# Differential attention scored twice: a pass for the row maxima, then transposed scores whose exponentials go straight into column-tiled output products

## The chip, the core and the metric

The kernel runs on one core of a Trainium2 chip. The metric is the device time of one launch in microseconds (us). The engines in the rows are PE (TensorE: matrix products, with PEld for the loading of its weights), DVE (VectorE), ACT (ScalarE), POOL (GpSimd) and SP (which issues DMA).

## The reference

One block of four layers on x of 4 x 256 tokens x 256 features, each with a layer norm before it and a residual sum after it: gated linear attention, a mixture of 64 experts, differential attention, and a mixture of experts again. The change lies in the differential attention, with 16 heads (H) of which each has two queries and two keys of 8 elements (HD) and one value of 16:

```python
s1 = jnp.einsum('bthd,bshd->bhts', q1, k1) * scale
p1 = jax.nn.softmax(s1, axis=-1)
o1 = jnp.einsum('bhts,bshd->bthd', p1, v)
s2 = jnp.einsum('bthd,bshd->bhts', q2, k2) * scale
p2 = jax.nn.softmax(s2, axis=-1)
o2 = jnp.einsum('bhts,bshd->bthd', p2, v)
```

The output of a head is o1 minus lambda times o2, normed over its 16 elements, weighed by gamma and projected by Wo.

## The kernel before

The four layers run one after the other, each as one block in which every engine has a stream of instructions written out by hand; semaphores order them. Inside `differential_attention` there are three parts. First the norm, the projections of q, k and v and the rotation of q and k, by tiles of 128 tokens. Then the heads: 4 batches of 16 heads, one after the other, 64 in all. Then the norm of the outputs, the projection by Wo, and the residual sum. The first experts of the next layer are loaded by SP meanwhile.

For the scores q and k are kept in two parts each (`split`: the upper bits of a float32 and the rest, made on DVE by `split_upper` and on POOL by `split_lower`), so that one product with 32 rows, in the type float32r, gives a score of full precision. `split_turn` transposes the parts of four (query, key) pairs at a time, and ACT copies them to `splitT`; such a pair stands in one of four groups of 32 partitions. There are 32 pairs and so 8 such groups to a batch.

One head goes through the engines like this. PE: `scores_of` makes 4 products of 128 queries x 256 keys into a PSUM tile `p_s` of two banks (L1336), with the queries on the partitions; there are two tiles, one for even and one for odd heads. DVE: `max_of` takes the maximum over the keys (L1548). ACT: `exps_of` makes 4 exponentials of 128x256, each with the maximum as bias and with the sum over the row added up beside it (L1449). DVE: `ratio_of` and `mix_of` turn the two softmaxes of a head into one matrix of weights, p1 + ratio * p2 (L1557, L1559, L1569). PE: `turn_mix` transposes it in 4 pieces to `p_t` (L1347). ACT: `copy_mix` copies it to `mixT` (L1458). PE: `values_of` multiplies it by the values, 2 products with 32 columns (L1360), where a padded copy of the values on POOL (`v_pad`, L1247) puts two heads into 32 columns. Once to a batch the outputs are copied, transposed back (`turn_outputs`, L1373), divided (`outputs_of`) and squared.

Each engine runs 1 to 2 heads beside the others: PE makes the scores of head h + 2, transposes head h - 1 and multiplies head h - 2 in one turn of its loop. The order of calls in `sequence` of each engine fixes this. The transposes for the next batch lie in the second half of a batch on PE and ACT. `p_w` is the PSUM bank in which they and the outputs of a batch land.

A float32 product leaves two matmul records in the trace, one behind the other (L1360: 128 calls, 256 records); a float32r product (L1336) and a transpose (L1347, L1304) leave one.

## Time and profile before

| | us |
|---|---|
| median of 3 runs | 908.69 (908.38 to 914.09) |
| profiled execution, time | 914.59 |
| profiled execution, span of its instructions | 912.8 |
| busy in the span: PE / DVE / ACT / POOL | 694.1 / 575.7 / 386.2 / 328.0 |
| the 64 heads (first score to last exponential) | 449.4 to 650.2, 200.8 |

The profiled execution took 5.9 us more than the median, and 1.8 us of its time lie outside its span. Sections of the span are read by windows, in us from its start. The row of the page that begins with PEclk cuts the span into 40 slices of 22.8 us; its digit is the clock that PE was granted, in tenths of full speed (9 is 90% or more). Full speed is 2.4 GHz, and the other level is 1.2 GHz. A busy PE is not a PE at its peak, since matmuls overlap and their ends are modelled.

### The profile page before, as it was taken

Reading aid. Unit: us, or ns where it says so; the run is one execution under the profiler, and the core shown is the slowest. Engines: PE = TensorE matmul, PEld = TensorE weight load, DVE = VectorE, ACT = ScalarE, POOL = GpSimd, SP = SyncE. Lnnn points to the kernel's source line nnn. Section 1 sums busy time; section 2 is a strip of 40 time slices with the busy share of each in tenths; the row PEclk is TensorE's granted clock in tenths of the full one; section 3 lists DMA queues with packets and bytes.
Section 4 is the critical chain, followed back from the end, with each engine's and each line's share of the span. In section 5 each row is a group of like instructions: output and inputs, shape, how many; then the busy total and the mean of one; then the engine's idle time right before and its main releaser. Section 6 shows DMA issues by size and latency. Waiting matters only on the chain. (4 is left out here: it accounts for less than half of the span.)

```text
span 912.8 us, 15581 instructions
## 1 busy us (share of the span) xinstructions
PE 694.1 (76%) x3996; PEld 496.3 (54%) x3996; DVE 575.7 (63%) x1493; ACT 386.2 (42%) x1170; POOL 328.0 (36%) x325
## 2 busy tenths in 40 slices
PE   4799997759898897107899797989575998888720
PEld 2355666648787776105545353544264886777620
DVE  4566674566465553385498989887656564555428
ACT  2545443213333333103469698896622333333310
POOL 2001000036777777302220202000003577777740
PEclk9999998759899999658859889795975999999985
DMA  9990000136897843659950000000012588784347
GB/s 304 309 361 8 0 1 1 50 89 194 242 293 227 264 148 118 234 205 268 344 192 2 0 1 0 0 1 1 0 50 75 170 271 254 243 271 150 119 178 302
DMA packets 130097, 135.56 MB, mean 149 GB/s; under 512 B 10777, under 2 KB 117290, under 8 KB 128003
## 3 DMA queue, kind: packets, MB, share of 16 engines
q1 hardware_dynamic: 115714, 93.84, 32.6%
q0 software_dynamic: 14336, 41.17, 14.5%
q8 instruction: 20, 0.33, 0.2%
q14 instruction: 27, 0.21, 0.1%
HBM read 98.02 MB, written 37.75 MB: 149 GB/s over the span
## 5 line engine op out<-in xcount | busy, mean ns | idle before, releaser
L835 POOL DMA_INDIRECT moe_xg<-xn_rows,moe_row x128 | 140.5, 1098 | 129.8 <-issue 73.2
L913 PE MATMUL moe_bank<-all_ring,moe_xgT 128*128 (+1 forms) x512 | 151.7, 422 | 0.0
L842 POOL DMA_INDIRECT y_rows<-moe_y,moe_y_row x128 | 135.0, 1054 | 39.8 <-issue 31.1
L1449 ACT ACTIVATE diff_prob<-diff_p_s,diff_neg_max 128x256 f32<-128x256 f32 x256 | 121.6, 542 | 1.3 <-DVE diff_neg_max L1548 1.3
L996 ACT ACTIVATE moe_y<-moe_bank,moe_weight 128x256 f32<-128x256 f32 x128 | 60.6, 474 | 139.3 <-DMA y_rows<-moe_y,moe_y_row 130.8
L1103 DVE TENSOR_TENSOR moe_h<-moe_act_g,moe_bank 128x128 f32<-128x128 f32 x128 | 36.8, 288 | 115.1 <-ACT moe_act_g L983 114.9
L913 PEld LDWEIGHTS moe_bank<-all_ring,moe_xgT 128*128 128x128 f32 x512 | 96.7, 210 | 8.1
L894 PEld LDWEIGHTS moe_bank<-all_cb,moe_hot 128*128 128x128 bf16 x1024 | 78.9, 162 | 19.6 <-DVE moe_hot L1071 18.9
L894 PE MATMUL moe_bank<-all_cb,moe_hot 128*128 128x2 bf16 x1024 | 77.8, 197 | 15.0 <-DVE moe_hot L1071 14.3
L1071 DVE TENSOR_TENSOR moe_hot<-all_cb,moe_pos 128x1024 bf16<-128x1024 bf16 x128 | 87.8, 690 | 0.8
L928 PE MATMUL moe_bank<-all_ring,moe_hT 128*128 (+1 forms) x256 | 80.5, 397 | 9.5 <-ACT moe_hT L989 9.5
L1096 DVE TENSOR_SCALAR moe_xgT<-moe_bank 128x256 f32<-128x256 f32 x128 | 54.1, 423 | 50.0 <-PE moe_bank L903 49.6
L1360 PE MATMUL diff_p_o<-diff_mixT,diff_v_pad 128*32 128x256 f32 x256 | 81.7, 450 | 5.2 <-ACT diff_mixT L1458 5.0
L903 PE MATMUL moe_bank<-all_cf,moe_xg 128*128 128x128 f32 x256 | 55.0, 299 | 35.3 <-DMA moe_xg<-xn_rows,moe_row 35.2
L1548 DVE TENSOR_REDUCE diff_neg_max<-diff_p_s 128x4 f32<-128x1024 f32 x64 | 77.9, 1218 | 4.5 <-PE diff_p_s L1336 4.2
L983 ACT ACTIVATE moe_act_g<-moe_bank 128x128 f32<-128x128 f32 x128 | 35.3, 276 | 87.5 <-PE moe_bank L913 87.3
L1449 ACT ACTIVATION_READ_ACCUMULATOR diff_prob<-diff_p_s,diff_neg_max 128x1 f32 x256 | 69.5, 276 | 0.0
L1569 DVE SCALAR_TENSOR_TENSOR diff_mix<-diff_prob,diff_ratio 128x256 f32<-128x256 f32 x128 | 67.5, 568 | 2.3 <-PE diff_p_t L1347 0.2
L366 PE MATMUL gla_pa<-gla_xnT,gla_wqk_head 128*128 128x512 f32 x128 | 60.1, 613 | 7.3 <-DVE gla_ks L626 5.5
L903 PEld LDWEIGHTS moe_bank<-all_cf,moe_xg 128*128 128x128 f32 x256 | 32.6, 151 | 55.1 <-DMA moe_xg<-xn_rows,moe_row 47.2
L1347 PE MATMUL diff_p_t<-all_cf,diff_mix 128*128 128x128 f32 x256 | 51.6, 335 | 13.1 <-DVE diff_mix L1569 12.9
L928 PEld LDWEIGHTS moe_bank<-all_ring,moe_hT 128*128 128x128 f32 x256 | 49.3, 198 | 22.3 <-issue 8.8
(214 smaller groups left out, 1094.3 us busy)
## 6 DMA issues: line engine op xcount, KB each, us to landing
all_ring<-in_L_ffn_w_gate_dram SPq DMA_DIRECT2D x128, 128.0 KB
all_ring<-in_L_ffn_w_up_dram SPq DMA_DIRECT2D x128, 128.0 KB
all_ring<-in_L_ffn_w_down_dram SPq DMA_DIRECT2D x32, 512.0 KB
y_rows<-all_zero SPq DMA_DIRECT2D x2, 8192.0 KB, 26.4
all_ring<-y_rows SPq DMA_DIRECT2D x16, 1024.0 KB, 11.9
xn_rows<-moe_xn SPq DMA_DIRECT2D x2, 1024.0 KB, 5.3
moe_xg<-xn_rows,moe_row POOLq DMA_INDIRECT x128, 3.6
y_rows<-moe_y,moe_y_row POOLq DMA_INDIRECT x128
```

The costliest lines, as they stand in the source:

```text
L835: pool.indirect_dma_start(xg[k + j][:, :], None, table[:, :], bass.IndirectOffsetOnAxis(ap=row[k // FIN][:, j:j + 1], axis=0), bounds_chec ...
L842: pool.indirect_dma_start(g.y_rows[:, :], bass.IndirectOffsetOnAxis(ap=y_row[k][:, 0:1], axis=0), y[k % NY][:, :], None, bounds_check=TOK ...
L894: last = pe.matmul(p_tab[:, (k % FIN) * 2:(k % FIN) * 2 + 2], hot[k % 2][:, :, n], g.numbers[:, n, :], start=(n == 0), stop=(n == NT - 1))
L903: last = pe.transpose(p_x[k % 2][:, c * P:(c + 1) * P], xg[k][:, c * P:(c + 1) * P], ident)
L913: last = pe.matmul(p_gu[k % 2][:, 0:2 * F], xgT[k % 2][:, c, :], g.ring[:, ds(slot, 1), c * 2 * F:(c + 1) * 2 * F].rearrange("p e f -> p ( ...
L928: pe.matmul(p_y[k % 2][:, 0:D], hT[k % 2][:, :], g.ring[:, ds(slot, 1), KD * 2 * F:WEXP].rearrange("p e d -> p (e d)"), start=True, stop=T ...
L996: act.activation(y[k % NY][:, :], p_y[k % 2][:, 0:D], ACT.Copy, scale=weight[k][:, 0:1]).then_inc(s.y_ready, 1)
L1071: dve.tensor_tensor(hot[k % 2][:, :, :], g.slot_number, pos[:, ds(e, 1), :].to_broadcast([P, CAP, NT]), ALU.is_equal).then_inc(s.hot_ready, 1)
L1360: last = pe.matmul(p_o[r:r + 32, half * SEQ:(half + 1) * SEQ], v_pad[:, c, h, :, :].rearrange("p a d -> p (a d)"), mixT[h % 2][:, c, :, :] ...
L1449: act.activation(prob[h % 2][:, t, i, :], p_s[h % 2][:, i, t, :], ACT.Exp, bias=neg_max[h % 2][:, 2 * i + t:2 * i + t + 1], accum_out=sums ...
L1548: dve.tensor_reduce(neg_max[h % 2][:, :], p_s[h % 2].rearrange("p a b s -> p (a b) s"), AX_X, ALU.max, negate=True).then_inc(s.max_ready, 1)
L1569: last = dve.scalar_tensor_tensor(mix[h % 2][:, t, :], prob[h % 2][:, t, 1, :], ratio[h % 2][:, t:t + 1], prob[h % 2][:, t, 0, :], ALU.mul ...
```

## The change

The weights p1 + ratio * p2 are no longer formed. Every (query, key) pair of a head (a unit; 32 to a batch, 128 in all) is scored twice. In the first pass (`scores`, into `p_a`) the queries stand on the partitions as before, and DVE takes only the maxima. After eight heads the negated maxima are split into two parts (`split_max`), transposed (`turn_max`) and copied to `maxT` (`copy_max`). In the second pass (`across`, into `p_b`) the keys stand on the partitions: a product gives the transposed scores, and another one with the same PSUM target, of a matrix of ones and zeros (`pick`) and `maxT`, takes off the maximum. ACT takes exponentials of 128x512 without bias and row sum. Their result is already the way the output product needs it: `values_of` makes, for two heads, 8 products of 32 columns at four column positions, once the maxima, transposes and copies of the weights are gone. A column of ones beside the 16 columns of values (`v`, 17 to a head) gives the sums. For every four heads the outputs are copied, transposed, divided and multiplied by -lambda on DVE (`outputs_of`); the two parts are added and bounded on POOL (`add_outputs`, `finish_outputs`).

A turn of the loop is here called a round: round r holds the first pass of head r of batch b and the second pass of the head 11 before it (`LAG`). So 11 rounds at the start hold a first pass alone, 53 hold both and 11 at the end a second pass alone. Both PSUM rings have three banks (`RING_OF`), one bank to a unit. Output products stand in even rounds, with the transposes for the next batch (`split_turn`) behind them, now spread over the batch; `turn_max` or `turn_outputs` stand in six of eight odd rounds. All of these go through the one bank `p_w`.

```diff
-SPLIT_STEPS = (1, 3)
+LAG = 11
+VROW = AH * (2 * HD + 1) + 15
+RING_OF = (0, 1, 2) * 5 + (1,)
+FREE_AT = tuple(next(d for d in range(1, 17) if RING_OF[(k - d) % 16] == RING_OF[k]) for k in range(16))
...
+        neg_max = [m.sb(f"neg_max{k}", [P, 2, 4, 4]) for k in range(2)]
+        max_parts = m.sb("max_parts", [P, 2, 4, 16, 2])
+        maxT = [m.sb(f"maxT{k}", [P, SEQ], F32R) for k in range(2)]
+        pick = m.sb("pick", [P, 4, P], F32R)
+        prob = [m.sb(f"prob{k}", [P, 4, 2 * SEQ]) for k in range(2)]
+        oT_now = [m.sb(f"oT_now{k}", [P, 2 * SEQ]) for k in range(2)]
+        over = m.sb("over", [P, 16])
+        part_o = [m.sb(f"part_o{k}", [P, 16, 2 * HD]) for k in range(2)]
         o_now = m.sb("o_now", [P, 2, AH, 2 * HD])
...
+        p_a = [m.ps(f"p_a{k}", [P, 512]) for k in range(3)]
+        p_b = [m.ps(f"p_b{k}", [P, 512]) for k in range(3)]
...
+                def add_outputs(b, pair):
+
+                    pool.wait_ge(s.part_ready, 4 * b + pair + 1 + 4)
+                    pool.sem_inc(s.pool_gate, 1)
+                    parts = part_o[pair % 2][:, :, :].rearrange("p (t h i) d -> p t h i d", t=2, i=2)
+                    pool.tensor_tensor(o_now[:, :, 4 * pair:4 * pair + 4, :], parts[:, :, :, 0, :], parts[:, :, :, 1, :],
+                                       ALU.add).then_inc(s.o_added, 1)
...
+                def finish_outputs(b):
...
+                    pool.tensor_scalar(sq[:, :, :], now, SQUARE_LIMIT, -SQUARE_LIMIT, ALU.min, ALU.max).then_inc(s.bound_ready, 1)
...
+                def scores(b, r, i, t):
+
+                    j = 2 * r + i
+                    q = j % GROUP * 32
+                    last = pe.matmul(p_a[RING_OF[j % 16]][:, t * SEQ:(t + 1) * SEQ], splitT[q:q + 32, 0, j // GROUP, t * P:(t + 1) * P],
+                                     splitT[q:q + 32, 1, j // GROUP, :], start=True, stop=True)
+                    if t == 1:
+                        last.then_inc(a_ready[j % GROUP], 1)
+
+                def across(b, h, i, c, shift):
+
+                    j = 2 * h + i
+                    q = j % GROUP * 32
+                    out = p_b[RING_OF[j % 16]][:, c * SEQ:(c + 1) * SEQ]
+                    if shift:
+                        last = pe.matmul(out, pick[q:q + 32, j // GROUP % 4, :], maxT[h // 8 % 2][q:q + 32, :], start=False, stop=True)
+                        if c == 1:
+                            last.then_inc(b_ready[j % GROUP], 1)
+                    else:
+                        pe.matmul(out, splitT[q:q + 32, 1, j // GROUP, c * P:(c + 1) * P], splitT[q:q + 32, 0, j // GROUP, :],
+                                  start=True, stop=False)
+
+                def free_a(b, r):
+                    if r % 2 == 0:
+                        pe.wait_ge(s.splitT_ready, NG * b + r // 2 + 1)
+                    unit = NQ * b + 2 * r + 1
+                    count = unit - FREE_AT[(2 * r + 1) % 16] + 1
+                    if not not_yet(b, count):
+                        pe.wait_ge(s.max_ready, count)
+
+                def free_b(b, h):
+                    if h % 8 == 0:
+                        pe.wait_ge(s.maxT_ready, 2 * b + h // 8 + 1)
+                    unit = NQ * b + 2 * h + 1
+                    count = unit - FREE_AT[(2 * h + 1) % 16] + 1
+                    if not not_yet(b, count):
+                        pe.wait_ge(s.exp_ready, count)
+
+                def values_of(b, group):
+
+                    pe.wait_ge(s.exp_ready, NQ * b + 4 * group + 4)
+                    if group % 2 == 0 and not not_yet(b, 4 * b + group // 2):
+                        pe.wait_ge(s.o_copied, 4 * b + group // 2)
+                    for c in range(2):
+                        for j in range(4):
+                            h = 2 * group + j // 2
+                            last = pe.matmul(p_o[32 * j:32 * j + 32, group % 2 * SEQ:(group % 2 + 1) * SEQ],
+                                             v[:, ds(2 * b + c, 1), h * (2 * HD + 1):h * (2 * HD + 1) + 32].rearrange("p n d -> p (n d)"),
+                                             prob[group % 2][:, j, c * SEQ:(c + 1) * SEQ],
+                                             start=(c == 0), stop=(c == 1), tile_position=(0, 32 * j))
+                            if c == 1:
+                                last.then_inc(pv_ready[j], 1)
+
+                def turn_max(b, half):
+                    pe.wait_ge(s.max_split, 2 * b + half + 1)
...
+                def turn_outputs(b, pair):
+
+                    pe.wait_ge(s.o_copied, 4 * b + pair + 1)
...
+                def sequence(b, first=False, last=False, end=False):
+
+                    for r in range(AH):
+                        bb, h = (b, r - LAG) if r >= LAG else (b - 1, AH + r - LAG)
+                        with_a, with_b = not end, not (first and r < LAG or end and r >= LAG)
+                        if with_a:
+                            free_a(b, r)
+                        if with_b:
+                            free_b(bb, h)
+                        if with_a:
+                            scores(b, r, 0, 0)
+                            scores(b, r, 1, 0)
+                        if with_b:
+                            across(bb, h, 0, 0, False)
+                            across(bb, h, 1, 0, False)
+                        if with_a:
+                            scores(b, r, 0, 1)
+                            scores(b, r, 1, 1)
+                        if with_b:
+                            across(bb, h, 0, 0, True)
+                            across(bb, h, 1, 0, True)
+                            across(bb, h, 0, 1, False)
+                            across(bb, h, 1, 1, False)
+                            across(bb, h, 0, 1, True)
+                            across(bb, h, 1, 1, True)
+                        if r == 14 and not end:
+                            values_of(b, 0)
+                        elif r % 2 == 0 and r <= 12 and not first:
+                            values_of(b - 1, r // 2 + 1)
...
+                            split_turn(b + 1, (r - 12) // 2, p_w)
...
+                            elif r in (4, 8):
+                                pe.wait_ge(s.part_ready, 4 * (b - 1) + r // 4 + 4)
...
+                            split_turn(b, (r + 4) // 2, p_w)
+                        elif r == 1 and not first:
...
+                            turn_max(b - 1, 1)
+                        elif r == 9 and not end:
...
+                            turn_max(b, 0)
+                        elif r % 4 == 3 and not first:
...
+                            turn_outputs(b - 1, r // 4)
...
-                scores_of(0, 1)
                 pe.wait_ge(s.v_ready, NT)
                 pe.wait_ge(s.splitT_ready, NG)
+                pe.wait_ge(s.pick_ready, 1)
...
+                def copy_max(b, half):
+                    act.wait_ge(s.max_turned, 2 * b + half + 1)
+                    act.activation(maxT[half][:, :], p_w[:, 0:SEQ], ACT.Copy).then_inc(s.maxT_ready, 1)
...
                 def exps_of(b, h):
...
+                    for i in range(2):
+                        j = 2 * h + i
+                        act.wait_ge(b_ready[j % GROUP], NG * b + j // GROUP + 1)
+                        if not (isinstance(b, int) and b == 0 and j // GROUP < 2):
+                            act.wait_ge(pv_ready[j % GROUP], NG * b + j // GROUP - 1)
+                        act.activation(prob[j // GROUP % 2][:, j % GROUP, :], p_b[RING_OF[j % 16]][:, :], ACT.Exp).then_inc(s.exp_ready, 1)
...
+                def copy_outputs(b, pair):
+                    for j in range(4):
+                        act.wait_ge(pv_ready[j], NG * b + 2 * pair + 2)
+                    if not (isinstance(b, int) and b == 0 and pair < 2):
+                        act.wait_ge(s.o_back, 4 * b + pair - 1)
+                    act.activation(oT_now[pair % 2][:, :], p_o[:, :], ACT.Copy).then_inc(s.o_copied, 1)
...
+                def sequence(b, first=False, last=False, end=False):
+                    for r in range(AH):
+                        if r in (13, 15) and not (last or end):
+                            copy_split(b + 1, (r - 13) // 2, p_w)
+                        elif r % 2 == 1 and r < 12 and not (first or end):
+                            copy_split(b, (r + 3) // 2, p_w)
+                        elif r == 2 and not first:
+                            copy_max(b - 1, 1)
+                        elif r == 10 and not end:
+                            copy_max(b, 0)
+                        if not (first and r < LAG or end and r >= LAG):
+                            exps_of(*((b, r - LAG) if r >= LAG else (b - 1, AH + r - LAG)))
+                        if r % 4 == 0 and not first:
+                            copy_outputs(b - 1, r // 4)
+                        if r == 6 and not (first or isinstance(b, int) and b == 1):
+                            squares_of(b - 2)
...
+                def max_of(b, r):
+                    for i in range(2):
+                        j = 2 * r + i
+                        dve.wait_ge(a_ready[j % GROUP], NG * b + j // GROUP + 1)
+                        if j % 16 < 2 and not not_yet(b, 2 * b + j // 16 - 1):
+                            dve.wait_ge(s.max_split, 2 * b + j // 16 - 1)
+                        dve.tensor_reduce(neg_max[j // 16][:, :, j % GROUP, j // GROUP % 4],
+                                          p_a[RING_OF[j % 16]].rearrange("p (t s) -> p t s", t=2), AX_X, ALU.max,
+                                          negate=True).then_inc(s.max_ready, 1)
...
+                def split_max(b, half):
...
+                def outputs_of(b, pair):
+
+                    n = 4 * b + pair
+                    back = p_w.rearrange("p (u d) -> p u d", d=32)
+                    dve.wait_ge(s.o_back, n + 1)
+                    dve.reciprocal(over[:, :], back[:, :, 2 * HD]).then_inc(s.over_step, 1)
...
+                    dve.tensor_tensor(part_o[pair % 2][:, :, :], back[:, :, 0:2 * HD],
+                                      over[:, :].unsqueeze(2).to_broadcast([P, 16, 2 * HD]), ALU.mult).then_inc(s.part_ready, 1)
...
+                    for r in range(AH):
+                        if r % 4 == 0:
+                            if r > 0 and not first:
+                                outputs_of(b - 1, r // 4 - 1)
...
+                        if not end:
+                            max_of(b, r)
+                        if r in (7, 15) and not end:
+                            split_max(b, r // 8)
```

PE, in the middle of a batch, one head before (`p_s` are the scores, `p_w` the transposes for the next batch, `p_o` the outputs, `p_t` the weights):

```order
L1336 MATMUL diff_p_s<-diff_splitT 128x256 x4
L1304 MATMUL diff_p_w<-all_cf,diff_split 128x128 x4
L1360 MATMUL diff_p_o<-diff_mixT,diff_v_pad 32x256 x2
L1347 MATMUL diff_p_t<-all_cf,diff_mix 128x128 x4
L1336 MATMUL diff_p_s<-diff_splitT 128x256 x4
```

The same place now, from the end of an odd round over an even round:

```order
L1426 MATMUL diff_p_w<-all_cf,diff_oT_now 128x128 x4
L1364 MATMUL diff_p_a<-diff_splitT 128x256 x2
L1379 MATMUL diff_p_b<-diff_splitT 128x256 x2
L1364 MATMUL diff_p_a<-diff_splitT 128x256 x2
L1375 MATMUL diff_p_b<-diff_maxT,diff_pick 128x256 x2
L1379 MATMUL diff_p_b<-diff_splitT 128x256 x2
L1375 MATMUL diff_p_b<-diff_maxT,diff_pick 128x256 x2
L1406 MATMUL diff_p_o<-diff_prob,diff_v 32x256 x8
L1338 MATMUL diff_p_w<-all_cf,diff_split 128x128 x4
```

The transposes of the weights are gone, 12 score products stand where 4 stood, and 8 output products follow each other in every other round where 2 stood in each.

DVE, in the first batch, a head and a split (`neg_max` are the maxima, `split` the parts of q or k), before:

```order
L1548 TENSOR_REDUCE diff_neg_max<-diff_p_s 128x4
L1557 RECIPROCAL diff_inv<-diff_sums 128x4
L1559 SCALAR_TENSOR_TENSOR diff_ratio<-diff_sums,diff_neg_lam,diff_inv 128x2
L1569 SCALAR_TENSOR_TENSOR diff_mix<-diff_prob,diff_ratio 128x256 x2
L1548 TENSOR_REDUCE diff_neg_max<-diff_p_s 128x4
L1522 TENSOR_SCALAR diff_split<-diff_qk 128x64x16
```

And now, rounds 0 to 7 of the second batch:

```order
L1660 TENSOR_REDUCE diff_neg_max<-diff_p_a 128x2 x8
L1680 RECIPROCAL diff_over<-diff_p_w 128x16
L1682 TENSOR_SCALAR diff_over<-diff_over,diff_neg_lam 128x8
L1686 TENSOR_TENSOR diff_part_o<-diff_p_w,diff_over 128x256
L1660 TENSOR_REDUCE diff_neg_max<-diff_p_a 128x2 x4
L1629 TENSOR_SCALAR diff_split<-diff_qk 128x16x16 x2
L1660 TENSOR_REDUCE diff_neg_max<-diff_p_a 128x2 x2
L1629 TENSOR_SCALAR diff_split<-diff_qk 128x32x8 x2
L1660 TENSOR_REDUCE diff_neg_max<-diff_p_a 128x2 x2
L1671 TENSOR_SCALAR diff_max_parts<-diff_neg_max 128x8x4
L1673 TENSOR_TENSOR diff_max_parts<-diff_neg_max,diff_max_parts 128x8x4
```

What stood on DVE between the exponentials and the transposes of each head is gone; two maxima of 512 elements remain for each head, and the dividing comes once in four heads.

PE, from the last projection into the first heads, before and now (`wT` and `xnT` are weights and normed input):

```order
L1322 MATMUL diff_p_w<-diff_wT,diff_xnT 128x256 x2
L1336 MATMUL diff_p_s<-diff_splitT 128x256 x12
L1347 MATMUL diff_p_t<-all_cf,diff_mix 128x128 x4
L1336 MATMUL diff_p_s<-diff_splitT 128x256 x4
L1360 MATMUL diff_p_o<-diff_mixT,diff_v_pad 32x256 x2
```

```order
L1356 MATMUL diff_p_w<-diff_wT,diff_xnT 128x256 x2
L1364 MATMUL diff_p_a<-diff_splitT 128x256 x40
L1417 MATMUL diff_p_w<-all_cf,diff_max_parts 128x128 x2
L1364 MATMUL diff_p_a<-diff_splitT 128x256 x6
L1379 MATMUL diff_p_b<-diff_splitT 128x256 x2
```

Where the first output product came after 16 scores, 46 scores of a first pass stand ahead of the second pass now.

## Rows read from the trace of the kernel before

**Rows 1.** The page: its span, and the granted clock in 40 slices.

```profile
span 912.8 us, 15581 instructions
PEclk9999998759899999658859889795975999999985
```

**Rows 2.** Stretches of the heads: busy us and count of each engine, granted clock, DMA.

```profile
449.40:650.20 200.80, 176.87 (x865) 92.08 (x864) 176.05 (x344) 165.84 (x606) 23.87 (x26) 0.82 0.10 36
454.60:478.40 23.80, 23.70 (x80) 11.69 (x80) 21.73 (x37) 15.49 (x58) 4.82 (x2) 0.50 0.62 212
484.00:503.00 19.00, 17.75 (x106) 9.75 (x106) 16.36 (x35) 19.00 (x70) 0.00 (x0) 1.00 0.01 3
571.00:581.00 10.00, 9.25 (x34) 4.90 (x35) 7.93 (x17) 6.17 (x21) 0.01 (x1) 0.51 0.00 0
```

**Rows 3.** Groups by line: busy us, mean ns; idle before, releaser.

```profile
L1449 ACT ACTIVATE diff_prob<-diff_p_s,diff_neg_max 128x256 f32<-128x256 f32 x256 | 121.6, 542 | 1.3 <-DVE diff_neg_max L1548 1.3
L1360 PE MATMUL diff_p_o<-diff_mixT,diff_v_pad 128*32 128x256 f32 x256 | 81.7, 450 | 5.2 <-ACT diff_mixT L1458 5.0
L1548 DVE TENSOR_REDUCE diff_neg_max<-diff_p_s 128x4 f32<-128x1024 f32 x64 | 77.9, 1218 | 4.5 <-PE diff_p_s L1336 4.2
L1569 DVE SCALAR_TENSOR_TENSOR diff_mix<-diff_prob,diff_ratio 128x256 f32<-128x256 f32 x128 | 67.5, 568 | 2.3 <-PE diff_p_t L1347 0.2
L1347 PE MATMUL diff_p_t<-all_cf,diff_mix 128*128 128x128 f32 x256 | 51.6, 335 | 13.1 <-DVE diff_mix L1569 12.9
```

**Rows 4.** DVE's and POOL's order of time near 560 us: start, us, engine, line.

```profile
559.80 2.38 POOL L1254 TENSOR_TENSOR diff_split<-diff_qk,diff_split 128x1024 f32<-128x1024 f32 x1 [3.39 <-DVE diff_split L1522]
559.91 2.94 DVE L1569 SCALAR_TENSOR_TENSOR diff_mix<-diff_prob,diff_ratio 128x256 f32<-128x256 f32 x2
```

**Rows 5.** PE's order of time, one head at full clock.

```profile
580.81 0.66 PE L1304 MATMUL diff_p_w<-all_cf,diff_split 128*128 128x128 f32 x4
581.40 1.05 PE L1360 MATMUL diff_p_o<-diff_mixT,diff_v_pad 128*32 128x256 f32 x4
582.38 0.66 PE L1347 MATMUL diff_p_t<-all_cf,diff_mix 128*128 128x128 f32 x4
582.97 0.50 PE L1336 MATMUL diff_p_s<-diff_splitT 32*128 32x256 f32 x4
583.40 0.33 PE L1304 MATMUL diff_p_w<-all_cf,diff_split 128*128 128x128 f32 x1
```

**Rows 6.** PE at 582.96 to 583.08: the first scores of a head.

```profile
582.97 0.39 PE L1336 MATMUL diff_p_s<-diff_splitT 32*128 32x256 f32 x2
```

**Rows 7.** PE's last output products, two heads one behind the other, in the same columns.

```profile
652.03 1.91 PE L1360 MATMUL diff_p_o<-diff_mixT,diff_v_pad 128*32 128x256 f32 x8
```

**Rows 8.** PE's order of time, one head at half clock.

```profile
575.39 1.12 PE L1347 MATMUL diff_p_t<-all_cf,diff_mix 128*128 128x128 f32 x4
576.44 0.79 PE L1336 MATMUL diff_p_s<-diff_splitT 32*128 32x256 f32 x4
577.20 1.91 PE L1360 MATMUL diff_p_o<-diff_mixT,diff_v_pad 128*32 128x256 f32 x4
579.04 0.47 PE L1347 MATMUL diff_p_t<-all_cf,diff_mix 128*128 128x128 f32 x1
```

**Rows 9.** The first scores and the first maxima, in order of time.

```profile
449.47 1.15 PE L1336 MATMUL diff_p_s<-diff_splitT 32*128 32x256 f32 x8
...
450.01 2.35 DVE L1548 TENSOR_REDUCE diff_neg_max<-diff_p_s 128x4 f32<-128x1024 f32 x2
```

**Rows 10.** Two lines by themselves: ns min/median/max, first and last start.

```profile
L1458 ACT ACTIVATE diff_mixT<-diff_p_t x64: 597/598/907, 455.8 to 652.1; 128x512 f32<-128x512 f32 x64
...
L1595 DVE TENSOR_REDUCE diff_sum_sq<-diff_sq x4: 678/678/687, 531.8 to 657.2; 128x32 f32<-128x512 f32 x4
```

**Rows 11.** The end of the heads, in order of time: last exponential, last variance.

```profile
649.43 0.49 ACT L1449 ACTIVATE diff_prob<-diff_p_s,diff_neg_max 128x256 f32<-128x256 f32 x1
...
658.05 0.17 DVE L1599 TENSOR_SCALAR diff_rms_var<-diff_sum_sq 128x32 f32<-128x32 f32 x1
```

More of the change, by code:

```diff
@@ L1205, in first_groups @@
+        a_ready = [m.sem(f"a_ready{k}") for k in range(4)]
+        b_ready = [m.sem(f"b_ready{k}") for k in range(4)]
+        pv_ready = [m.sem(f"pv_ready{k}") for k in range(4)]
         def first_groups(n):
@@ L1366, in turn_outputs @@
-                def turn_outputs(b):
-                    pe.wait_ge(s.o_copied, b + 1)
-                    if not (isinstance(b, int) and b == BATCH - 1):
-                        pe.wait_ge(s.splitT_ready, NG * (b + 2))
+                def scores(b, r, i, t):
[5 more added lines that the diff above has]
+                        last.then_inc(a_ready[j % GROUP], 1)
@@ L1425, in _ @@
             def _(act):
-                flat = [p_s[k].rearrange("p a b s -> p (a b s)") for k in range(2)]
-                banks = [flat[k][:, c * 512:(c + 1) * 512] for k in range(2) for c in range(2)]
                 norm_root(act, ln)
@@ L1442, in exps_of @@
                 def exps_of(b, h):
-                    n = AH * b + h
-                    act.wait_ge(s.max_ready, n + 1)
-                    if not (isinstance(n, int) and n < 2):
-                        act.wait_ge(s.mix_ready, n - 1)
-                    for t in range(2):
-                        for i in range(2):
-                            act.activation(prob[h % 2][:, t, i, :], p_s[h % 2][:, i, t, :], ACT.Exp,
-                                           bias=neg_max[h % 2][:, 2 * i + t:2 * i + t + 1],
-                                           accum_out=sums[:, h, t, i:i + 1]).then_inc(s.prob_ready, 1)
@@ L1665, in constants @@
     cf[:, CF + D:CF + WROW] = 2 * TOK * TOPK
+    for k in range(4):
+        cf[:, CF + WROW + k * P:CF + WROW + (k + 1) * P] = (p[:, None] % 32) // 2 == k
     cf[:, CF_ONE] = 1.0
```

392 lines of the change are left out of this document (164 added, 228 removed).

## The prediction

> **What bounds the kernel now.** The page first: the span is 912.8 us, and the clock row says where PE lost its full speed [rows 1]. The change touches nothing but the heads of the differential attention, so I read windows there [rows 2]. From the first score to the last exponential 200.8 us pass, 3.14 us for each of 64 heads. The reader is to see that no engine has much room: PE is busy 176.9, DVE 176.1 and ACT 165.8 of them. Which one ends last changes inside a batch. At 484 to 503, full clock, ACT is busy all of 19.00 us. At 571 to 581 PE has half its clock and is busy 9.25 of 10. The groups by line say what the time goes for [rows 3]: 256 exponentials on ACT, 64 maxima of 1024 elements (1.22 us) and 128 weighted sums on DVE, 256 transposes and 256 records of output products on PE. A third thing is seen in the order of time: where POOL splits (2.38 us), the two sums of a head, which read and write SBUF, take 2.94 us [rows 4]. And one stretch of 23.8 us, 454.6 to 478.4, has a clock of 0.50 throughout [rows 2].
>
> **What goes and what it leaves on DVE and ACT.** DVE loses the sums, ratios and reciprocals of every head. It keeps two maxima of 512 elements. Two maxima of 1024 together take 2.35 us, so the second adds 1.13 to the first's 1.22 [rows 3, 9]; half of that is 0.57, and 512 elements from SBUF take 0.68 [rows 10]. I take 0.66, nearer the row of the same width. With the dividing (some 0.8 us in four heads, an estimate from three steps narrower than rows 10's), the splitting and the sums of squares DVE needs some 1.8 us a head. ACT makes two exponentials of 512 columns; no row shows one, so I take the copy of 512 columns, 0.60 [rows 10] (not above 2 x 0.54, two of 256 with row sums [rows 3]). With one copy for two heads, one for four and the small ones ACT needs 1.7 us a head. Both would allow a head in 1.8 us in place of 3.14. The stalls behind POOL mostly go, since maxima read PSUM and the sums of weights no longer exist; what is left for POOL comes in smaller pieces, and ahead of nothing that a head waits for. So the question is PE.
>
> **PE, priced by starts.** I take distances from one start to the next, since they hold the change from one kind of product to the other [rows 5]: four transposes 0.59, four output records 0.98, four scores 0.43.
>
> Scores: two products on different groups of 32 partitions span 0.39, and all four of a head span 0.50 [rows 5, 6]. So a further pair adds 0.11, half of the 0.215 that one output record of the same 256 columns adds (below): the two of a pair run beside each other. A round with both passes has six pairs. First and second pass stand on different partition groups in every round (the lag of 11 is odd), so two pairs may share a step. Four steps give 0.43 + 2 x 0.11 = 0.65, six give 0.87, and six at 0.22 (half of 0.43) would give 1.3. I take 0.75, between the first two, as the 0.11 is a row.
>
> Output products: eight records in the same columns span 1.91, four span 1.05 [rows 5, 7], so records come 0.215 apart, one behind the other. Two heads now need 8 products and 16 records. One after the other that is 16 x 0.215 + 0.12 = 3.56 (0.12 is what the 0.98 holds beyond 4 x 0.215). If products at different columns run beside each other, the second record of one still stands behind its own first and ahead of the next product's first; then each product adds one step: 9 x 0.215 + 0.12 = 2.05. If all four run at once, 4 x 0.215 + 0.12 = 0.98. No row shows two column positions in a row. I take 2.05, by the nearest row, the two scores beside each other on two partition groups [rows 6].
> The Trainium skill (TensorE: Matmul & The Clock Gate, Part 3: Packing small matmuls) says that products in different column strips run concurrently, with 2.38x measured for three, and that matmuls start strictly in their order; the first agrees with the scores of rows 6, and for columns no row here shows it. By 2.38x the block would take 3.44 / 2.38 + 0.12 = 1.57, an estimate, and the kernel 877.
>
> An even round thus takes 0.75 + 2.05 + 0.59 (split transposes) = 3.4. In an odd round PE has 0.75 + 0.59 at most, but it may not run ahead: with three banks to a ring the next round waits until the first exponential of this one is done. Before, the first maximum started 0.54 after the first score, of which the second pair's start is 0.22 [rows 9]; so a reader starts 0.32 behind the last product's start. That start lies at 0.44 to 0.66; then 0.6 for the exponential and under 0.1 to hand over give 1.4 to 1.7, and I take 1.6. The ring's sixteenth place breaks its rhythm, so that four rounds of a batch wait for the second reader too: 0.3 to 0.6 each, 1.8 a batch, 6 in all. A pair of rounds is 5.0, a head 2.5.
>
> **The sum.** First 11 rounds, first pass alone: two maxima set the pace, 11 x 1.33 = 14.6, and 1.6 for splitting q, k and maxima in between (an estimate, six pieces narrower than the 0.68 of rows 10): 16.2. Then 53 rounds: 26 x 3.4 + 27 x 1.6 + 6 = 137.6. Last 11, second pass alone: six even ones 0.75 + 2.05, five odd ones 1.6, 1.2 for the ring, less 0.9 as the last exponential stands ahead of its outputs: 25. The start waits for the rotation's end and the copies: the second head's scores waited so before, and 0.65 is the half of their 1.15 [rows 9]. Clock: PE does little in the first 11 rounds, like the stretch that had 0.50 [rows 2], and will enter the full rounds at half clock, where blocks take nearly twice as long (1.84 for 0.98, 1.05 for 0.59 [rows 5, 8]). Before, it came back after stretches of dense work, so one or two pairs of rounds: 4. Together 16.2 + 137.6 + 25 + 0.65 + 4 = 183.5 against 200.8, 17 less.
>
> After the last exponential 8.3 us passed to the last variance, 649.92 to 658.22 [rows 11]. Now a block of values (2.05), a copy (0.6), transposes (0.6), three DVE steps (0.8), two of POOL (1.5, an estimate between half and all of rows 4's 2.38 for 1024 elements), square (0.6), sums (1.0) and seven hand-overs stand there: 7.9, no change that counts. The table `pick`, its copy (0.6 on ACT) and POOL's wider memsets lie under norm and projections. If that cover failed they would cost 1 us.
>
> The profiled execution would go from 914.59 to 897.6. It stood 5.9 over the median, so from the median, 908.69, I forecast 892. About 1% (9 us) is what a measurement here can tell from no change.
>
> **Rivals.** (1) Slower: the column tiles don't run beside each other, which is also the case in which the change doesn't do what it says. An output block then takes 3.56, 1.5 more in 32 even rounds: +48, 940. For it: no row shows columns side by side. Against: rows 6. It decides as soon as a block exceeds 2.7 us (0.55 x 32 is the gain of 17). (2) All four at once: 1.07 less in 32 blocks, -34, 858. A pair of rounds would be 3.9, still above DVE's and ACT's 3.5. Against it stands that a product's two records share a place and come one behind the other [rows 7]. (3) One bank `p_w` for all transposes: 14 uses a batch, each to be read by ACT or DVE before PE's next. If each round loses 0.3 us more, 53 x 0.3 = 16 eat the gain: 908. For it: PE waits in its order, with the next scores queued behind. Against: a reader has nearly a round. (4) The clock stays at half for half of the full rounds: a pair of rounds is 8.8 there, 13 x 3.8 = 50 more: 942 to 950. For it: 23.8 us in one piece at 0.50 [rows 2]. Against: denser PE work than before, without the stalls of rows 4.
>
> **How the numbers follow.** Forecast 0.45 (its own range 880 to 903, by the score steps, odd rounds and clock), rival 1 0.22, rival 2 0.15, rival 3 0.12, rival 4 0.06. The predicted time is 892. Faster by over 1%: 0.40 of the forecast's share and all of rival 2, 0.55. Within 1%: 0.05, rival 3's 0.10 and 0.01, 0.16. Slower: 0.22 + 0.06 + 0.01 = 0.29. From 855 to 943 leaves out rival 4, the upper third of rival 1 and the lower third of rival 2, some 0.19.
>
> **What would show it.** In the profile after: starts of output records of different columns (one step of 0.215 to a product, or two, or none); even rounds of 3.4 and odd ones of 1.6; maxima of 0.66 and exponentials of 0.6; granted clock 1.0 from the second batch on; first 11 rounds in 16 us; DVE and ACT idle a third of the time. Wrong would be: exponentials much over 0.6, an odd round as long as an even one, or a clock that falls in every odd round.

## The result, and the profile after

| | before | after |
|---|---|---|
| median of the runs beside each other, us | 909.26 (908.38 to 914.09) | 861.97 (858.93 to 872.52) |
| ratio | | 0.9448, 95% interval 0.9412 to 0.9484 |
| profiled execution, time, us | 914.59 | 862.23 |
| the heads, first score to last exponential, us | 200.8 | 143.6 |

One of the four runs after took 872.52 us in a slower state; it is in the median and the range above, and not in the ratio.

The kernel became 5.5% faster. The time lies inside the wide range of 855 to 943, but not inside the forecast's own 880 to 903, and the gain is 47 us and not the 17 that were forecast: it is what rival 2 gives (858), which had a chance of 0.15. The heads lost 57.2 us. The whole span lost 52.6, since 3.3 us more stood ahead of the heads and 1.3 more behind them.

The page of the kernel after, span and granted clock (before: [rows 1]):

```profile
span 860.2 us, 15933 instructions
PEclk9999999766899999975796899999756999999965
```

Windows of the heads after: us, busy us and count of PE, PEld, DVE, ACT and POOL, granted clock, DMA share, GB/s. They answer to [rows 2].

```profile
452.70:596.30 143.60, 114.78 (x1433) 73.22 (x1434) 104.77 (x219) 94.15 (x178) 30.34 (x45) 0.92 0.14 50
456.80:480.70 23.90, 15.29 (x106) 9.94 (x105) 18.06 (x35) 5.29 (x10) 5.69 (x8) 0.50 0.65 227
480.70:596.30 115.60, 97.81 (x1316) 62.19 (x1316) 83.21 (x179) 88.86 (x168) 23.39 (x36) 1.00 0.01 2
```

The reader is to see that DVE and ACT gave up 71 and 72 us of work (176.05 to 104.77, 165.84 to 94.15), and PE 62, although 12 score products stand where 4 stood. At full clock PE is busy 97.81 of 115.60; nobody else is nearer to the bound. The groups by line, where [rows 3] had 121.6 us of exponentials and 81.7 of output products:

```profile
L1660 DVE TENSOR_REDUCE diff_neg_max<-diff_p_a 128x2 f32<-128x512 f32 x128 | 82.3, 686 | 22.8 <-PE diff_p_a L1364 22.2
L1560 ACT ACTIVATE diff_prob<-diff_p_b 128x512 f32<-128x512 f32 x128 | 69.5, 595 | 24.4 <-PE diff_p_b L1375 23.5
L1406 PE MATMUL diff_p_o<-diff_prob,diff_v 128*32 128x256 f32 x512 | 35.1, 393 | 0.0
```

There are 512 output records now, twice as many as before, and they cost 35.1 us of PE's time and not 81.7. How, shows PE's order of time over an even round (from 542.57) and into the odd one behind it (from 544.83); [rows 5] showed a head of before in the same way:

```profile
542.57 0.38 PE L1364 MATMUL diff_p_a<-diff_splitT 32*128 32x256 f32 x2 [0.77 <-ACT diff_prob L1560]
542.58 0.38 PE L1379 MATMUL diff_p_b<-diff_splitT 32*128 32x256 f32 x2
542.76 0.31 PE L1364 MATMUL diff_p_a<-diff_splitT 32*128 32x256 f32 x2
...
543.03 0.28 PE L1375 MATMUL diff_p_b<-diff_maxT,diff_pick 32*128 32x256 f32 x2
543.25 1.07 PE L1406 MATMUL diff_p_o<-diff_prob,diff_v 128*32 128x256 f32 x16
544.25 0.66 PE L1338 MATMUL diff_p_w<-all_cf,diff_split 128*128 128x128 f32 x4
544.83 0.38 PE L1364 MATMUL diff_p_a<-diff_splitT 32*128 32x256 f32 x2
...
545.59 0.66 PE L1426 MATMUL diff_p_w<-all_cf,diff_oT_now 128*128 128x128 f32 x4
```

From start to start: the score block 543.25 - 542.57, 0.7; the output block 544.25 - 543.25, 1.00; the split transposes 0.58; together 2.26. In 1.00 us 16 records went through, which at one position would come 0.215 apart. A narrow window, 543.24 to 543.30, shows four of them starting together:

```profile
543.25 0.42 PE L1406 MATMUL diff_p_o<-diff_prob,diff_v 128*32 128x256 f32 x4
```

The longest waits between 452 and 597 (engine and line that wait, what for: us in total, times, longest):

```profile
ACT diff_prob L1560 <- PE diff_p_b L1375: 23.5, 36, 2.6
DVE diff_neg_max L1660 <- PE diff_p_a L1364: 22.2, 37, 2.5
...
PE diff_p_a L1364 <- ACT diff_prob L1560: 13.9, 20, 1.2
PE diff_p_a L1364 <- DVE diff_neg_max L1660: 9.5, 11, 1.5
```

ACT and DVE wait for PE in the even rounds, PE for ACT (a free bank) in the odd ones; nearly all its waits for DVE lie in the rounds with a first pass alone. Before, the exponentials waited 1.3 us in all and the maxima 4.5 [rows 3].

### The profile page after: what moved, and what is told of

It reads as the page before. It is cut to its first block and busy times, and to the rows that moved or that the text cites. A ratio compares the mean times of both kernels' runs of the same rounds, so it can differ in the third digit from the quotient of the medians.

```text
span 860.2 us, 15933 instructions
## 1 busy us (share of the span) xinstructions
PE 636.9 (74%) x4572; PEld 481.9 (56%) x4572; DVE 505.8 (59%) x1371; ACT 313.9 (36%) x743; POOL 336.4 (39%) x348
## 5 line engine op out<-in xcount | busy, mean ns | idle before, releaser
L1660 DVE TENSOR_REDUCE diff_neg_max<-diff_p_a 128x2 f32<-128x512 f32 x128 | 82.3, 686 | 22.8 <-PE diff_p_a L1364 22.2
L906 PE MATMUL moe_bank<-all_cf,moe_xg 128*128 128x128 f32 x256 | 55.0, 300 | 35.7 <-DMA moe_xg<-xn_rows,moe_row 35.4
L1560 ACT ACTIVATE diff_prob<-diff_p_b 128x512 f32<-128x512 f32 x128 | 69.5, 595 | 24.4 <-PE diff_p_b L1375 23.5
L1364 PE MATMUL diff_p_a<-diff_splitT 32*128 32x256 f32 x256 | 35.5, 355 | 24.7 <-ACT diff_prob L1560 13.9
L1140 DVE TENSOR_TENSOR all_ring<-all_ring 128x1024 f32<-128x1024 f32 (+2 forms) x48 | 37.3, 778 | 27.7 <-DMA all_ring<-y_rows 26.6
L992 ACT ACTIVATE moe_hT<-moe_bank 128x128 f32<-128x128 f32 x128 | 35.6, 278 | 26.4 <-PE moe_bank L925 26.3
L1364 PEld LDWEIGHTS diff_p_a<-diff_splitT 32*128 32x128 f32 x256 | 22.2, 205 | 38.7 <-issue 24.4
```

The source lines that it names most:

```text
L906: last = pe.transpose(p_x[k % 2][:, c * P:(c + 1) * P], xg[k][:, c * P:(c + 1) * P], ident)
L1364: last = pe.matmul(p_a[RING_OF[j % 16]][:, t * SEQ:(t + 1) * SEQ], splitT[q:q + 32, 0, j // GROUP, t * P:(t + 1) * P], splitT[q:q + 32, 1, ...
L1560: act.activation(prob[j // GROUP % 2][:, j % GROUP, :], p_b[RING_OF[j % 16]][:, :], ACT.Exp).then_inc(s.exp_ready, 1)
L1660: dve.tensor_reduce(neg_max[j // 16][:, :, j % GROUP, j // GROUP % 4], p_a[RING_OF[j % 16]].rearrange("p (t s) -> p t s", t=2), AX_X, ALU.max,
```

## The experiments

Theory A: a record of the output block waits only for records at its own column position, so that four positions take 16 records in 4 steps of 0.215. Theory B: the order of the calls fixes the steps, and the four fit together because the calls alternate the positions. Theory C: the columns do little, and the time comes from the relief of DVE and ACT. All ratios are to the kernel before, of runs on the same chip. Its median was 909.26, 911.80 and 912.68 us in the three sets of runs (the kernel after; e1 to e4; e5 to e7), so a difference of medians from two sets is good to some 3 us.

**Order of the output products** (e1).

```diff
-                    for c in range(2):
-                        for j in range(4):
+                    for j in range(4):
+                        for c in range(2):
```

> The 8 output products of a group are called column by column (both key halves of a column behind each other) instead of key half by key half; the same work and result. Theory A (products at different column positions run beside each other whatever the order of the calls): the block of 16 records keeps its 4 steps, 1.0 us, and the time stays within 1% of 862. Theory B (matmuls start strictly in the order of the calls, and the block was short only because neighbouring calls stood at different columns): a column's four records stand one behind the other and only the last lies beside the next column's first, 13 steps of 0.215, 2.9 us, 1.9 more in 32 even rounds: about 920.

Measured: 866.11 us, ratio 0.9498 (0.9458 to 0.9537). All four records of one position are now called ahead of the first of the next. Still four start together, and the block lasts as long; PE's order of time, a window over a whole block and then one of its first 0.05 us:

```profile
525.42 1.09 PE L1406 MATMUL diff_p_o<-diff_prob,diff_v 128*32 128x256 f32 x16
526.44 0.66 PE L1338 MATMUL diff_p_w<-all_cf,diff_split 128*128 128x128 f32 x4
...
525.42 0.44 PE L1406 MATMUL diff_p_o<-diff_prob,diff_v 128*32 128x256 f32 x4
```

1.02 from block to transposes, where it was 1.00. B falls: records pass others that were called ahead of them at another position. The semaphores say the same. The last record of each unit raises one (`pv_ready`), and in the order of the calls these are records 4, 8, 12 and 16; here they start 13th to 16th, at 526.09 to 526.13.

**All products at one column position** (e2): the four units write the same 32 rows of `p_o`. The loops stand in the order of e1, and four products ahead of the heads write `p_o` once.

```diff
-                    for c in range(2):
-                        for j in range(4):
+                    for j in range(4):
+                        for c in range(2):
...
-                            last = pe.matmul(p_o[32 * j:32 * j + 32, group % 2 * SEQ:(group % 2 + 1) * SEQ],
+                            last = pe.matmul(p_o[0:32, group % 2 * SEQ:(group % 2 + 1) * SEQ],
...
-                                             start=(c == 0), stop=(c == 1), tile_position=(0, 32 * j))
+                                             start=(c == 0), stop=(c == 1), tile_position=(0, 0))
...
+                for k in range(4):
+                    pe.matmul(p_o[:, k * P:(k + 1) * P], g.mask, g.mask, start=True, stop=True)
```

> All output products stand at column position 0 and write the same 32 partitions, so that 96 of the 128 rows of outputs are not computed (they hold numbers written once at the start); all instructions, copies and waits stay. If the columns side by side are what makes the block short, it takes 16 steps, 3.56 us, 2.56 more in 32 even rounds: 944, slower than the kernel before. Rival theory C (the gain comes from the work that DVE and ACT lost, and PE does not set the pace): within 10 us of 862.

Measured: 942.50 us, ratio 1.0359 (1.0309 to 1.0409). The same place in its trace:

```profile
558.24 3.64 PE L1406 MATMUL diff_p_o<-diff_prob,diff_v 128*32 128x256 f32 x16
561.81 0.66 PE L1338 MATMUL diff_p_w<-all_cf,diff_split 128*128 128x128 f32 x4
```

The block takes 3.57 us, 2.57 more than after, which makes 82 us in 32 blocks; the median is 80.5 above that of the kernel after. C falls: with DVE and ACT relieved just as much, but without the columns, the change is slower than what it replaced. What the columns alone would give, with the old work on DVE and ACT, was not run; as these two were busy 176.05 and 165.84 us in the heads [rows 2], they could not have come down to 143.6. The semaphores of this block also answer whether e1's order was undone before it reached PE: with the same loops and one position, the records that raise them start 4th, 8th, 12th and 16th (558.91, 559.77, 560.64, 561.50), as they were called.

**Two column positions** (e5): units 0 and 1, then 2 and 3, at columns 0 and 32; `p_o` is written once ahead of the heads as in e2.

```diff
-                    for c in range(2):
-                        for j in range(4):
+                    for j2 in range(2):
+                      for c in range(2):
+                        for j in (2 * j2, 2 * j2 + 1):
...
-                            last = pe.matmul(p_o[32 * j:32 * j + 32, group % 2 * SEQ:(group % 2 + 1) * SEQ],
+                            last = pe.matmul(p_o[32 * (j % 2):32 * (j % 2) + 32, group % 2 * SEQ:(group % 2 + 1) * SEQ],
...
-                                             start=(c == 0), stop=(c == 1), tile_position=(0, 32 * j))
+                                             start=(c == 0), stop=(c == 1), tile_position=(0, 32 * (j % 2)))
```

> The eight output products of an even round stand at two column positions instead of four (products 0 and 1 at columns 0 and 32, then products 2 and 3 in the same places; half of the output rows are left uncomputed). Theory A (a record waits only for the records at its own position): each position now has four products, 8 records, so the last record starts 7 x 0.215 = 1.5 us after the first and the block takes 8 x 0.215 + 0.12 = 1.84 us in place of 1.0; 32 even rounds are 0.86 longer, 27 us: about 889 us. Theory D (all products of the block share PE, up to some number at a time, whatever their position): block unchanged near 1.0 and 862 us. The prediction's own rule (one step of 0.215 for each product, so 2.05 whatever the columns) would give 896 us for this kernel, and would have given it for four columns too.

Measured: 888.96 us, ratio 0.9733 (0.9700 to 0.9766).

```profile
540.10 1.92 PE L1407 MATMUL diff_p_o<-diff_prob,diff_v 128*32 128x256 f32 x16
541.95 0.66 PE L1338 MATMUL diff_p_w<-all_cf,diff_split 128*128 128x128 f32 x4
```

1.85 us for 8 steps, against 3.57 for 16 and 1.00 for 4: that is 0.215 for each step at one position and 0.13 to 0.14 at the end, however many positions run beside each other. 0.85 more in 32 blocks is 27.2 us, and the median is 27.0 above that of the kernel after. A stands, and D, which gave 862, falls.

**First and second pass apart** (e3): the four products of the first pass are called ahead of the eight of the second.

```diff
+                            scores(b, r, 0, 1)
+                            scores(b, r, 1, 1)
                         if with_b:
                             across(bb, h, 0, 0, False)
                             across(bb, h, 1, 0, False)
-                        if with_a:
-                            scores(b, r, 0, 1)
-                            scores(b, r, 1, 1)
```

> In a round the four products of the first pass are called first and the eight of the second pass behind them, instead of in turn; same work and result. If products of both passes share steps because they stand on four different partition groups, six steps stand where four stood: 0.2 us more in 53 rounds, even ones directly and odd ones through the later exponential: 873. Rival (the two passes never shared a step): 862, no change.

Measured: 861.17 us, ratio 0.9419 (0.9358 to 0.9479): no change, and what I expected fell. The trace shows why:

```profile
541.98 0.39 PE L1364 MATMUL diff_p_a<-diff_splitT 32*128 32x256 f32 x2 [0.77 <-ACT diff_prob L1558]
541.99 0.38 PE L1379 MATMUL diff_p_b<-diff_splitT 32*128 32x256 f32 x2
542.17 0.31 PE L1364 MATMUL diff_p_a<-diff_splitT 32*128 32x256 f32 x2
```

The first products of the second pass start at 541.99, 0.18 ahead of two of the first pass that were called before them. For row groups, too, the order of the calls doesn't fix the steps. The other reading named there, that the passes never shared a step, is wrong as well: they share them in both orders.

**An even ring** (e4): the three banks of each ring are taken in turn over all units, and the breaks at the sixteenth place are gone.

```diff
...
-                    out = p_b[RING_OF[j % 16]][:, c * SEQ:(c + 1) * SEQ]
+                    out = p_b[(NQ * b + j) % 3][:, c * SEQ:(c + 1) * SEQ]
...
-                    count = unit - FREE_AT[(2 * h + 1) % 16] + 1
+                    count = unit - 3 + 1
...
```

> The three banks of each ring are taken in turn over all 128 units (the loop over batches is written out, so that the place is known), instead of beginning anew every 16 units; each round then waits for the first reader of the round before. In the profile after, the rounds where the ring breaks take 1.9 to 2.0 us where their neighbours take 1.52, four in a batch: 4 x 4 x 0.4 = 6.4 less, about 856. Rival: the bank of the transposes or DVE takes the place of that wait: 862, no change.

Measured: 854.99 us, ratio 0.9360 (0.9310 to 0.9409), 7 us less than after; the intervals of the two ratios just don't touch. In the kernel after, odd rounds take 1.52 us, or 1.9 to 2.0 where the ring breaks, as the one from 484.96:

```profile
484.96 0.38 PE L1364 MATMUL diff_p_a<-diff_splitT 32*128 32x256 f32 x2
...
486.97 0.38 PE L1364 MATMUL diff_p_a<-diff_splitT 32*128 32x256 f32 x2 [0.71 <-ACT diff_prob L1560]
...
489.23 0.38 PE L1364 MATMUL diff_p_a<-diff_splitT 32*128 32x256 f32 x2
...
490.74 0.39 PE L1364 MATMUL diff_p_a<-diff_splitT 32*128 32x256 f32 x2
```

In e4 they take 1.52 at full clock, but for two, one in each of the last two batches of a first pass, which take 2.26. There the rival came true: DVE sums the squares ahead of its maxima, and PE waits for a maximum.

```profile
536.08 0.38 PE L1364 MATMUL diff_p_a<-diff_splitT 32*128 32x256 f32 x2
...
536.54 0.68 DVE L1692 TENSOR_REDUCE diff_sum_sq<-diff_sq 128x32 f32<-128x512 f32 x1
...
537.55 2.59 DVE L1660 TENSOR_REDUCE diff_neg_max<-diff_p_a 128x2 f32<-128x512 f32 x4
...
538.34 0.38 PE L1364 MATMUL diff_p_a<-diff_splitT 32*128 32x256 f32 x2 [0.94 <-DVE diff_neg_max L1660]
```

Its profiled execution had half clock up to 494.0 and took 863.0, so only its full-clock rounds are read.

**Fewer ones on POOL** (e7, on top of e4): the ones beside the values are written where they are needed.

```diff
-                pool.memset(v[:, :, :], 1.0).then_inc(s.v_ones, 1)
+                pool.memset(v[:, :, 0:AH * (2 * HD + 1)].rearrange("p n (h d) -> p n h d", d=2 * HD + 1)[:, :, :, 2 * HD], 1.0)
+                pool.memset(v[:, :, AH * (2 * HD + 1):VROW], 1.0).then_inc(s.v_ones, 1)
```

> The even ring of the run before, and the ones on POOL written only into the columns that need them (144 columns of each token tile, no longer 2296 elements a partition). If POOL's memset of 2.0 us is what held DVE's step of the norm at 1.32 us in place of 0.34, that step is 0.34 again and the time some 0.8 us under the even ring's 855.0, about 854 us. Rival: the step is long for another reason, no change.

Measured: 853.00 us, ratio 0.9358 (0.9326 to 0.9390); 2 us from e4 is too little to tell by time. The line of DVE's norm tells it, in the kernel after and then in e7 (ns min/median/max, first and last start):

```profile
L118 DVE TENSOR_SCALAR diff_ln_var<-diff_ln_mean_var x1: 1323/1323/1323, 410.7 to 410.7; 128x8 f32<-128x8 f32 x1
```

```profile
L118 DVE TENSOR_SCALAR diff_ln_var<-diff_ln_mean_var x1: 170/170/170, 406.1 to 406.1; 128x8 f32<-128x8 f32 x1
```

The memsets that are left write 128 and 120 elements a partition, 31 to a token tile and not 144. The step takes 0.17 us and not the 0.34 of before, where a memset of 0.95 us stood beside it. In both kernels the step ended with the memset (412.03 and 412.01 after, 408.63 and 408.61 before); in e7 the memsets are over when it starts.

**PE kept busy in the first pass** (e6, on top of e7): one product more in each of the first 11 rounds, read by nobody.

```diff
+                        if first and r < LAG:
+                            pe.matmul(p_o[:, 0:384], ident, xnT[:, 0, 0:384], start=True, stop=True)
```

> As the run ahead of it, and in the first 11 rounds PE makes one more product of 128x384 per round, whose result nobody reads. If the half clock from 456.8 on comes from PE's idle time in the rounds that hold a first pass alone, the granted clock is 1.0 through the first full rounds, which then take 3.8 us a pair at once: 2 us less than in the changed kernel's trace (the 5 full rounds before 480.7), up to 6 us less where the stretch lasted to 494. So about 850 to 852 us. Rival 1: the clock falls all the same, and the time is that of the run ahead, 854. Rival 2: PE's extra 0.65 us a round comes into the path of DVE's maxima, up to 11 x 0.3 = 3 us more, 857.

Measured: 849.16 us, ratio 0.9303 (0.9271 to 0.9335), the fastest of all. Its interval still touches e7's, and its profiled execution took 851.24 us where e7's took 849.38, as its heads began 5.3 us later. So the windows must tell what the product did; of e7 the heads and its half-clock stretch, then of e6 the heads, the same time and what was left at half clock:

```profile
447.80:585.90 138.10, 115.11 (x1434) 73.52 (x1435) 104.62 (x219) 94.34 (x178) 30.37 (x45) 0.91 0.16 56
452.10:476.00 23.90, 15.91 (x116) 10.61 (x114) 17.95 (x36) 5.89 (x11) 5.70 (x8) 0.50 0.72 245
```

```profile
453.10:588.00 134.90, 119.20 (x1456) 73.49 (x1457) 104.83 (x219) 94.22 (x178) 30.36 (x45) 0.99 0.17 57
457.00:474.40 17.40, 14.31 (x107) 7.83 (x110) 16.84 (x32) 4.07 (x8) 4.22 (x6) 1.00 1.01 345
...
474.40:477.80 3.40, 3.40 (x30) 1.80 (x30) 1.60 (x4) 1.52 (x3) 1.48 (x3) 0.50 0.02 5
```

PE is busy 4.1 us more and the heads are 3.2 shorter: 3.4 us at half clock in place of 23.9. The clock fell all the same, but later and for less. The other runs agree: the mean granted clock of a whole execution is 0.886 to 0.895 in the five of e6 and 0.856 to 0.878 in the six of e7. That all of the 3.8 us between the medians comes from this isn't shown.

## Why the prediction missed

**The output block, the step that failed.** I took 2.05 because "the second record of one still stands behind its own first and ahead of the next product's first". The first half holds: at one position records come 0.215 apart (e2, e5). The second half is wrong: the next product's first record stands at another position and waits for nothing. Measured 1.00, the lower bound of 0.98; e2 gives the upper bound of 3.56 (3.57), and e5 a value between. 1.05 too much in 32 blocks is 33.6 us. In the heads alone the forecast was 182.8 and the measurement 143.6; of these 39.2 us the score blocks and odd rounds make some 5 (0.07 and 0.08 in 32 rounds each). For the profiled execution the forecast of 897.6 stood only 35.4 above its 862.23, since 4.6 us came back outside the heads and I had put 0.65 there. The reason that I set against rival 2, "a product's two records share a place and come one behind the other", was true and no reason. Rows 6 could have told it: the pair there, on different groups of partitions, ran beside each other, and nothing in it said that what is called earlier goes first. By the rule that products in different column strips run concurrently (the Trainium skill, TensorE: Matmul & The Clock Gate, Part 3: Packing small matmuls) the block would have come out lower, and the traces agree: 3.57 / 1.00 is 3.6x for four strips, 3.57 / 1.85 is 1.9x for two, beside its 2.38x for three. The rule that the Trainium skill has next to it there, that matmuls start strictly in their order, leans the way I leaned; e1 and e3 show starts ahead of earlier calls at other positions, and the measurement decides.

**Score block.** Taken 0.75, measured 0.7; two passes share steps, as taken, though not for the order of the calls (e3).

**Odd rounds.** Taken 1.6, measured 1.52, set by the ring as described: PE waits for ACT's exponential. The ring's breaks cost 0.4 to 0.5 in four odd rounds of a batch, inside the 0.3 to 0.6; taking them away was worth 7 us where I had 6.

**DVE and ACT.** Maxima taken 0.66, measured 0.686; exponentials 0.60, measured 0.595. Both are idle for about a quarter to a third of the heads (104.77 and 94.15 of 143.60).

**First pass and clock.** Taken 16.2 for the first 11 rounds, and 4 for the clock, put into the full rounds. From the first score to the first product of the second pass it took 17.85, in PE's order of time 452.71 to 470.56:

```profile
452.71 0.50 PE L1364 MATMUL diff_p_a<-diff_splitT 32*128 32x256 f32 x4 [0.58 <-DVE diff_turn L1644]
...
470.56 0.58 PE L1379 MATMUL diff_p_b<-diff_splitT 32*128 32x256 f32 x2
```

With an even ring it was 17.04 (e7, 447.80 to 464.84), and with the clock held as well 16.06 (e6, 453.08 to 469.14). So the work was sized well. Some 0.8 is the ring's break, for which I had put nothing into the first pass, and 1.0 is the clock's price there, where maxima wait for slower scores. The first full rounds came in gaps of 2.0, 2.2 and 2.0 at half clock, in the kernel after as in e7, where e6 has 1.52 three times: 1.7 us. With the 1.0 of the first pass the clock cost 2.7, or 3.2 by the heads of e7 and e6, and I had 4.

The stretch that I compared it to was misread. At 454.6 to 478.4, with a clock of 0.50, PE was busy 23.70 of 23.80 us [rows 2]. The little work stood ahead of that fall, 1.58 us of 5.20, as 1.69 of 4.10 stood ahead of the fall after; first before, then after:

```profile
449.40:454.60 5.20, 1.58 (x13) 0.92 (x12) 4.26 (x10) 3.71 (x16) 2.20 (x5) 1.00 1.08 384
```

```profile
452.70:456.80 4.10, 1.69 (x14) 1.10 (x16) 3.50 (x6) 0.00 (x0) 1.26 (x1) 1.00 1.08 386
```

So the half clock near the start of the heads is no new cost of the change; it lasted 23.8 us before and 23.9 after. The forecast of 1.0 from the second batch on holds: 1.00 from 480.70 to the last exponential.

**Start and end.** From the end of the last exponential to that of the last variance it takes 7.4 us (596.33 to 603.71), where 7.9 was the estimate and 8.3 stood before [rows 11].

```profile
595.24 1.09 ACT L1560 ACTIVATE diff_prob<-diff_p_b 128x512 f32<-128x512 f32 x2 [0.82 <-PE diff_p_b L1375]
...
603.54 0.17 DVE L1696 TENSOR_SCALAR diff_rms_var<-diff_sum_sq 128x32 f32<-128x32 f32 x1
```

The cover for POOL's memset failed where I hadn't looked: not ACT or the projections but a DVE step of the norm stood beside it, 1.32 us in place of 0.34 before. From DVE's first step on the statistics to the first score it took 42.7 us (410.03 to 452.71), 41.9 before (407.62 to 449.47) and 42.4 in e7 (405.45 to 447.80). So the memset cost 0.3 at the first score, and some 0.5 of the start's price of 0.65 is left. (That price was called the half of 1.15, which is 0.58.) That the layer began 2.4 us later than before I take for no effect of the change: the code ahead of it is the same, and in e7 it began earlier than before.

**The other rivals.** Rival 1 is what e2 built: 942.5, forecast 940, and it would have been slower, as its price said. (Its threshold of 2.7 us should be 2.6, 2.05 and 0.55.) Rival 3 finds no support: PE starts the transposes into `p_w` right behind the output block, and its long waits are for exponentials and maxima. The transposes waited 0.9 us in all for a reader of `p_w`, and the loading of their operands 7.9, never over 0.4 at a time. Rival 4 didn't come: of the full rounds only the first 10 us had half clock.

## What to carry over

Price small products by position: add up the records at each column position (or row group) and take the longest sum; the order in which they are called added nothing here (e1, e3). When a bound depends on whether things run beside each other, ask which two share a place, and give the case in which none does its full weight. A stretch with little for PE is paid for in it and in the rounds behind it (here 1.0 and 1.7 us), and a product that nobody reads can be worth its time there.

## What the runs showed of the hardware

- Records at different column positions, and products on different row groups, start within some hundredths of a us of each other even when others of an earlier call stand between them (525.42 in e1, 541.99 in e3); at one position they come 0.215 apart. A block of 16 records took 3.57 us at one position, 1.85 at two and 1.00 at four.
- A memset of 2.01 us on POOL beside a DVE step on 8 elements made it 1.32 us, one of 0.95 us made it 0.34, and with none beside it the step took 0.17; in the first two cases it ended with the memset.
- One product of 128x384 more per round (2 records, 0.91 us) held the granted clock at 1.00 (2.4 GHz) through the first pass; without it, the clock fell to 0.50 (1.2 GHz) 4.3 us after the first score and stayed there for 23.9 us. With it, it still fell for 3.4 us, 474.4 to 477.8, a few rounds later.
- In the kernel before the clock stayed at 0.50 from 454.6 to 478.4 although PE was busy 23.70 of these 23.80 us.
